# The first attention item's norms moved into the scan's last unit, its projections between the last sums, and the keys kept in one tile

## The chip, the cores and the metric

The kernel runs on 8 cores of one Trainium2 chip. Each core gets two of the 16 images and runs the same program; no data pass between cores. The metric is device time in microseconds of the slowest core, from one launch. Engines are named as in the profile: PE (TensorE), DVE (VectorE), ACT (ScalarE), POOL (GpSimd), SP (SyncE, which issues the DMAs here).

## The reference

Four blocks follow each other on images of 32 x 32 tokens with 96 channels: a focal modulation block, a gated convolution block, a selective scan in four directions with 16 states, and shifted-window attention with an MLP. The change lies at the border of the last two. Cut to what matters:

```
y  = scan(x) + D*x, four directions merged     # last scan tile -> sums -> merge -> tokens
x  = layer_norm(y) * ln_weight + ln_bias       # "scan norm"
h  = layer_norm(x, ln1)                        # "norm 1"
q, k, v = windows(roll(h)) @ qkv_w.T + qkv_b   # 16 windows of 64 tokens, 6 heads of 16
a  = softmax(q*scale @ k + rel + mask) @ v     # per window and head
x2 = x + roll_back(a @ proj_w.T + proj_b)
out = x2 + gelu(layer_norm(x2, ln2) @ w1 + b1) @ w2 + b2
```

## The kernel before

**The scan.** A core's work is 2 images x 3 channel blocks = 6 units (`UNITS`) of 16 states, so 96 tiles (`TILES96`) of 128 partitions (4 directions x 32 channels) x 1024 positions. For each tile PE spreads a row of B into PSUM (`fill`, L1236), DVE multiplies it with dt*x (`times_b`, L1465), ACT makes the decay (`exp`, L1364), DVE scans (L1476), POOL multiplies the state with C (L1545), and PE adds the state to the sum in PSUM banks 0 and 1 with an identity product (`summation`, L1279). For every fourth tile POOL makes the product with B instead (L1533). The order on each engine is the order of the Python code; engines meet by semaphores. PE sums a tile four tiles late (`LAG`), so behind the last `fill` it still has the sums of tiles 90 to 95. The state of the last tile is weighted by DVE (L1503). Then ACT and DVE bring the sums into token order (L1444, L1509: `sums`, `y_out`), PE merges the directions (`merge`, L1256), ACT copies, PE turns into tokens (`tokens`, L1267), ACT copies into `xw`.

**The window block.** Its 4 items (`ITEMS`) are the halves of the images: items 0 and 1 come from image 0, whose tokens are in `xw` long before the scan ends; items 2 and 3 come from image 1. `pipeline` runs steps v = 0, 1, 2, ...; in step v the item v-1 has its norms (`at(1)`), item v-2 its projections (`at(2)`, `in_unit` on PE, `yT_out` and `q_out` on ACT, `in_out` on DVE), item v-3 its attention (`at(3)`), item v-4 its output projection and MLP (`at(4)`). A step has six units (`IN_UNITS`): turn, q0, q1, k0, k1, v for the projections, each behind the eviction of the one before, since all use PSUM bank 6 (`in_ps`). PE fills the gaps of a step with identity products (`keep_warm`, L197): six in each unit of a step that has no attention in it, one where it has.

PE, ACT and DVE begin at v = 2. Item 0's norms (v = 1) are written out apart: on DVE the statistics of the scan norm (L133 to L140) behind L1503, the rest behind `y_out`. POOL makes the inverse root (L145) and the affine of the scan norm (L2021, L2023). Step 2 waits on PE until the tokens of all items are out (`scan.evacuated`).

**Queries and keys.** The six heads lie as three pairs in rows of 32. Queries and keys are each in two tiles of 96 x 512, even heads in one, odd heads in the other, with 16 of each 32 rows zero.

Of the kernel before, what the change touches and what calls it, by code (L numbers as in the profile page):

```python
# [1024 lines left out]
FILL_AT = TILES96 - 5  # L1025
# [98 lines left out]
def scan_tiles(ph, sc):  # L1124
# [3 lines left out]
    t.plain = sb("plain", [P, L])  # L1128
# [3 lines left out]
    t.rest, t.left, t.part = sb("rest", [P, L]), sb("left", [P, L]), sb("part", [P, 3, L], BF16)  # L1132
# [6 lines left out]
def selective_scan(nc, block, ph, d, k, x, sc, win, banks):  # L1139
# [6 lines left out]
    xs, dt, dx, left, part, rows = sc.xs[:, 0], sc.dt, sc.dx, sc.left, sc.part, sc.rows  # L1146
# [76 lines left out]
    def _(pe):  # L1223
# [135 lines left out]
        last.tensor = epilogue  # L1359

    @block.scalar
    def _(act):
# [49 lines left out]
        def step(t):  # L1412
# [46 lines left out]
    def _(dve):  # L1459
# [121 lines left out]
class WindowTiles:  # L1581
# [62 lines left out]
def window_block(nc, block, ph, d, k, x, win, banks, scan, out_stored):  # L1644
# [9 lines left out]
    probT_ps, value_ps, headsT_ps, in_ps, out_ps = (bank(n) for n in range(3, 8))  # L1654
# [9 lines left out]
    IN_UNITS = (("turn", 0), ("q", 0), ("q", 1), ("k", 0), ("k", 1), ("v", 0))  # L1664
# [48 lines left out]
    def _(pe):  # L1713
        def scores(m, t):
            u = m.buf(2)
            wait_earlier(pe, biased, pair(m, t - 1))
            if t == 0:
                pe.wait_ge(k_ready, part(m, 2, 1))
                pe.wait_ge(q_ready, part(m, 2, 1))
            for r in range(HP):  # L1720
                rows = slice(32 * r, 32 * r + 32)
                for tile in range(2):
                    for side in range(2):
                        cols = window(t, side)
# [104 lines left out]
        scan.tensor()  # L1829
        pe.wait_ge(w_loaded, 16 * 8)  # L1830
        pe.wait_ge(set_up, win.FILLS)
        pe.wait_ge(scan.evacuated, scan.all_read)
        pipeline(pe, step, ITEMS, 4, start=2)

    @block.scalar
    def _(act):
# [28 lines left out]
        def yT_out(m):  # L1865
# [3 lines left out]
            src = in_ps[0:C, :].rearrange("c (wi r w) -> c wi r w", r=WS, w=W)  # L1869
# [377 lines left out]
```

## Time and profile before

| what | us |
|---|---|
| median of 3 runs (lowest, highest) | 747.52 (742.10, 747.78) |
| the profiled execution | 746.21 |
| its span on core 7, the slowest | 744.4 |
| spans of the others | 733.6 to 741.0 |
| mean granted clock of PE, core 7 / others | 0.862 / 0.870 to 0.879 |

The span is read from core 7. The scan's last tile ends there at 592.0, the projections of item 0 run from 607.1 to 622.1, and the four steps with attention in them, v = 3 to 6, run from 622.1 to the end at 744.4, with the last MLP behind them. A clock of 1.00 in a row is 2.4 GHz on PE, 0.50 is 1.2 GHz.

### The profile page before, as it was taken

To read this page: it belongs to the slowest core of one execution; us is meant where nothing else is said; L and a number is where in the kernel's file an instruction comes from. 1 tells how busy PE (TensorE), PEld (TensorE's weight loads), DVE (VectorE), ACT (ScalarE), POOL (GpSimd) and SP (SyncE) were. 2 spreads that over 40 slices of the span, in tenths; PEclk is the share of its full clock that TensorE was granted. 3 is DMA by queue.
4 is the path that set the end of the run, shared out by engine and by line. 5 is a ranking of instruction groups with operands and counts; after the bars stand their busy time and mean duration, and the time that the engine had idled before them with its cause. 6 is when DMAs were issued, how large, how long until landed. Compare 5 with 4: busy or idle time off the path is not lost.

```text
span 744.4 us, 10522 instructions; the slowest of 8 cores (733.6 to 744.4 us)
## 1 busy us (share of the span) xinstructions
PE 592.9 (80%) x4132; PEld 321.1 (43%) x4132; DVE 520.0 (70%) x769; ACT 321.7 (43%) x427; POOL 359.4 (48%) x193
## 2 busy tenths in 40 slices
PE   1856449998837687979979976989978968998795
PEld 0555436663817522322332322332422446666564
DVE  3549924423267338999999999999999836577522
ACT  1249103332256054535936743746638232244331
POOL 4025033211000016799999996999999522121001
PEclk9986558997777699989999998999999898569969
DMA  6820170000102118942136980112121000000000
GB/s 156 234 55 4 31 214 2 0 1 0 55 1 52 36 52 198 246 101 87 59 89 158 218 200 20 55 31 55 29 56 28 1 0 2 1 1 13 11 1 22
DMA packets 28562, 47.94 MB, mean 64 GB/s; under 512 B 18089, under 2 KB 19330, under 8 KB 27586
## 3 DMA queue, kind: packets, MB, share of 16 engines
q1 hardware_dynamic: 28514, 47.27, 25.4%
q8 instruction: 33, 0.54, 0.3%
q14 instruction: 15, 0.12, 0.1%
HBM read 42.24 MB, written 5.01 MB: 63 GB/s over the span
## 4 chain that ended last, share of the span: by engine, by line
DVE 25%; issue 18%; PE 18%; ACT 2%; POOL 1%; DVEq 0%; ACTq 0%
DVE s_banks L1465 11%; DVE s_state L1476 8%; PE s_banks L1279 4%; PE s_banks L1772 2%; PE s_banks L1241 2%; PE s_banks L1799 2%; PE s_banks L197 2%; PE s_banks L1793 1%; PE s_banks L1743 1%; DVE s_c_rep L153 1%; PE s_banks L1733 1%; DVE w_bias L1625 1%; PE s_banks L1725 1%; PE s_banks L1236 1%; PE s_banks L1766 1%
## 5 line engine op out<-in xcount | busy, mean ns | idle before, releaser
L1545 POOL TENSOR_TENSOR s_state<-s_state,s_c_rep 128x1024 f32<-128x1024 f32 x95 | 222.1, 2359 | 24.9 <-DVE s_state L1476 24.8
L1279 PE MATMUL s_banks<-s_state,ident 128*128 128x512 f32 x384 | 189.7, 627 | 0.0
L1476 DVE TENSOR_TENSOR_SCAN s_state<-s_decay,s_banks 128x1024 f32<-128x1024 f32 x75 | 171.5, 2287 | 2.8 <-ACT s_decay L1364 0.3
L1279 PEld LDWEIGHTS s_banks<-s_state,ident 128*128 128x128 f32 x384 | 73.8, 198 | 104.1 <-issue 77.7
L1364 ACT ACTIVATE s_decay<-s_dt,s_a_neg 128x1024 f32<-128x1024 f32 x75 | 85.3, 1143 | 34.6 <-DVE s_state L1476 34.2
L1465 DVE TENSOR_TENSOR s_banks<-s_dx,s_banks 128x1024 f32<-128x1024 f32 x75 | 90.6, 1209 | 7.3 <-PE s_banks L1230 5.0
L1236 PE MATMUL s_banks<-s_rows,s_sel 96*128 96x512 bf16 x138 | 44.7, 408 | 35.2 <-DVE s_state L1476 35.2
L1364 ACT ACTIVATE s_banks<-s_dt,s_a_neg 128x1024 f32<-128x1024 f32 x21 | 23.5, 1118 | 81.9 <-DVE s_state L1476 81.8
L1236 PEld LDWEIGHTS s_banks<-s_rows,s_sel 96*128 96x128 bf16 x138 | 12.1, 103 | 87.8 <-DVE s_state L1476 62.9
L1533 POOL TENSOR_TENSOR s_b_rep<-s_dx,s_b_rep 128x1024 f32<-128x1024 f32 x21 | 49.4, 2353 | 0.0
L145 POOL TENSOR_TENSOR w_w_n_rstd<-w_w_n_var,minus_half 128x4 f32<-128x4 f32 x12 | 12.2, 1014 | 76.1 <-DVE w_w_n_var L140 76.1
L1476 DVE TENSOR_TENSOR_SCAN s_state<-s_banks,s_b_rep 128x1024 f32<-128x1024 f32 x21 | 47.6, 2265 | 0.0
L1518 POOL TENSOR_TENSOR s_left<-s_rest,s_part 128x1024 f32<-128x1024 f32 x2 | 4.3, 2130 | 83.0 <-ACT s_part L1364 83.0
L416 DVE COPY b_lev<-b_gel 32x512 f32<-32x512 f32 x51 | 30.4, 597 | 9.4 <-ACT b_gel L473 8.6
L1429 ACT ACTIVATE scan_y<-s_plain 32x1024 f32<-32x1024 f32 x20 | 30.5, 1526 | 0.4
L253 PE MATMUL b_ps<-b_lev,tw_chunk 96*32 96x64 f32 (+1 forms) x768 | 19.3, 276 | 12.1 <-DVE b_lev L416 6.1
L145 POOL TENSOR_TENSOR c_c_n_rstd<-c_c_n_var,minus_half 128x4 f32<-128x4 f32 x8 | 8.1, 1018 | 40.4 <-DVE c_c_n_var L140 40.4
L197 PE MATMUL s_banks<-ident 128*128 128x128 f32 x144 | 25.1, 307 | 0.0
L1241 PE MATMUL s_banks<-scan_xT,ident 96*32 96x512 f32 x96 | 24.9, 826 | 0.0
L1241 PE MATMUL s_banks<-scan_xT,scan_wc 96*32 96x512 f32 x96 | 23.2, 826 | 2.0 <-PEq L768 2.0
L1772 PE MATMUL s_banks<-s_c_rep 96*96 96x512 f32 x32 | 24.0, 841 | 0.9 <-ACT s_c_rep L1874 0.9
L197 PEld LDWEIGHTS s_banks<-ident 128*128 128x128 f32 x144 | 22.7, 222 | 2.9 <-issue 2.8
(225 smaller groups left out, 961.2 us busy)
## 6 DMA issues: line engine op xcount, KB each, us to landing
s_c_rep<-scratch_rows SPq DMA_DIRECT2D x120, 128.0 KB, 4.2
s_b_rep<-scratch_rows SPq DMA_DIRECT2D x84, 128.0 KB, 3.0
tw_chunk<-in_tw SPq DMA_DIRECT2D x5, 1152.0 KB, 16.3
tw_chunk<-in_tw SPq DMA_DIRECT2D x2, 1536.0 KB, 26.3
scratch_parts<-s_part SPq DMA_DIRECT2D x2, 768.0 KB, 4.7
scratch_rows<-s_rest SPq DMA_DIRECT2D x2, 512.0 KB, 3.3
x<-in_x SPq DMA_DIRECT2D x2, 384.0 KB, 3.9
scratch_mix<-b_acc SPq DMA_DIRECT2D x3, 256.0 KB, 3.0
```

The costliest lines, as they stand in the source:

```text
L197: nc.tensor.matmul(bank[:, 0:P], ident[:, :], ident[:, :], start=True, stop=True)
L416: last = copy(*spread_copy(lev[level + 1], gel[level], bank, c, s, FOCAL[level + 1][0] // 2))
L1236: return nc.tensor.matmul(out, sel[:, n % GROUP, :], rows[:, m, g, half(h)], start=True, stop=True)
L1241: last = nc.tensor.matmul(out[quadrant(o), :], weights(o), scan_half(xT[:, m], o, h), start=True, stop=True)
L1279: last = nc.tensor.matmul(ysum[:, half(h)], k.ident[:, :], state[:, t % RING, half(h)], start=(n == 0), stop=(n == NS - 1))
L1364: return nc.scalar.activation(dst, src, *a, **kw)
L1429: nc.scalar.activation(y[quadrant(o), v % DB, :].rearrange("p (r w) -> p r w", w=W), scan_view(sc.plain[quadrant(o), :], o), ACT.Copy).the ...
L1465: nc.vector.tensor_tensor(inputs[t % 2][:, :], dx[:, u % 2, :], inputs[t % 2][:, :], ALU.mult).then_inc(multiplied, 1)
L1476: nc.vector.tensor_tensor_scan(state[:, t % RING, :], factor, term, 0.0, ALU.mult, ALU.add).then_inc(scanned, 1)
L1533: nc.gpsimd.tensor_tensor(product, dx[:, t // NS % 2, :], product, ALU.mult).then_inc(pool_multiplied, 1)
L1545: nc.gpsimd.tensor_tensor(state[:, t % RING, :], state[:, t % RING, :], c_rep[:, n, :], ALU.mult).then_inc(weighted, 1)
L1772: nc.tensor.matmul(in_ps[0:C, :], (qw if kind == "q" else kw)[:, n * C:(n + 1) * C], yT[0:C, u, :], start=True, stop=True).then_inc(q_done ...
```

## The change

What it does, in four parts.

1. **Norms of item 0 inside the last unit.** DVE takes the statistics of the scan norm behind tile 80, its scaling behind tile 82, the statistics of norm 1 behind tile 91, its scaling behind tile 93. POOL takes the inverse roots behind tiles 81 and 91 and the affine behind tile 83. The centred tiles of both norms now lie in `left` and `plain`, which are free by then.
2. **Projections of item 0 between the last sums.** PE has the sums of tiles 92 and 93, the turn (bank 2), the sum of 94, q0 and q1 (banks 3, 4), the sum of 95, k (bank 5) and v (bank 3), and then the merge. No identity products stand between. Item 1's norms are on DVE and POOL behind the last tile and around `y_out`. The pipeline begins at v = 3; step 2 is gone.
3. **Keys in one tile.** All six heads' keys are one tile of 96 x 512; the odd heads' queries move to the other 16 rows of each 32. An item has one key product and one eviction instead of two, `v` moves up a unit, and the sixth unit is empty ("none").
4. **ACT's five fills** (L1641: zeros and ones in `vv`, `yT`, `aT`) start at tile 89 instead of 91.

PE around the end of the scan. Before, from the sums behind tile 93's to the first projections of item 0 (`s_state` sums, `s_fold` merge, `s_rest` tokens; L1760 is the turn, L1772 the q and k products, L197 identity products):

```order
L1236 MATMUL s_banks<-s_rows,s_sel 128x512 x2
L1279 MATMUL s_banks<-s_state,ident 128x512 x4
L1712 UNCONDITIONAL_BRANCH
L1279 MATMUL s_banks<-s_state,ident 128x512 x8
L1256 MATMUL s_banks<-scan_y,s_fold 32x512 x2
L1267 MATMUL s_banks<-ident,s_rest 128x96 x8
L1760 MATMUL s_banks<-ident,s_c_rep 96x128 x4
L197 MATMUL s_banks<-ident 128x128 x6
L1772 MATMUL s_banks<-s_c_rep 96x512
```

Now, from the same place (L1280 is the sum, L1776 the turn, L1785 q, L1789 k, L1797 v, L1733 the first scores):

```order
L1280 MATMUL s_banks<-s_state,ident 128x512 x4
L1776 MATMUL s_banks<-ident,s_plain 96x128 x4
L1280 MATMUL s_banks<-s_state,ident 128x512 x2
L1785 MATMUL s_banks<-s_c_rep 96x512 x2
L1280 MATMUL s_banks<-s_state,ident 128x512 x2
L1789 MATMUL s_banks<-s_c_rep 96x512
L1797 MATMUL s_banks<-s_c_rep 64x48 x16
L1257 MATMUL s_banks<-scan_y,s_fold 32x512 x2
L1268 MATMUL s_banks<-ident,s_rest 128x96 x8
L1733 MATMUL s_banks<-s_dt,s_c_rep 64x64 x12
L1776 MATMUL s_banks<-ident,s_plain 96x128 x4
```

The turn and four products of item 0 moved from behind the tokens to between and behind the last two sums, ahead of the merge, and the scores of item 0 stand directly behind the tokens.

DVE behind the last tile's weighting. Before (L153 scales, L1509 is `y_out`, L1951 the eviction of a key product):

```order
L1503 TENSOR_TENSOR s_state<-s_state,s_c_rep 128x1024
L1920 UNCONDITIONAL_BRANCH
L133 BN_STATS w_w_n_part<-xw 128x6 x4
L137 BN_AGGR w_w_n_moments<-w_w_n_part 128x2 x4
L140 TENSOR_SCALAR w_w_n_var<-w_w_n_moments 128x4
L1509 COPY scan_y<-s_banks 32x512 x4
L153 TENSOR_SCALAR s_c_rep<-xw,w_w_n_moments,w_w_n_rstd 128x96 x4
```

Now, from the last tile's scan (L1474) on (L1988 the eviction of the keys, L1995 of the values):

```order
L1474 SCALAR_TENSOR_TENSOR s_state<-s_decay,s_banks 128x1024
L1503 TENSOR_TENSOR s_state<-s_state,s_c_rep 128x1024
L133 BN_STATS w_w_n_part<-xw 128x6 x4
L137 BN_AGGR w_w_n_moments<-w_w_n_part 128x2 x4
L140 TENSOR_SCALAR w_w_n_var<-w_w_n_moments 128x4
L153 TENSOR_SCALAR s_left<-xw,w_w_n_moments,w_w_n_rstd 128x96 x4
L1512 COPY scan_y<-s_banks 32x512 x4
L1988 TENSOR_SCALAR s_dt<-s_banks,cols 96x512
```

Item 0's norms stand ahead of this piece, among the tiles, and item 1's scan norm ahead of `y_out`.

The diff, without renamed indices and the layout of the key weights:

```diff
-FILL_AT = TILES96 - 5
+FILL_AT = TILES96 - 7
+CENTER_AT, SCALE_AT, CENTER1_AT, SCALE1_AT = TILES96 - 16, TILES96 - 14, TILES96 - 5, TILES96 - 3
...
         def epilogue():
-            for t in range(TILES96, TILES96 + LAG):
-                for s in summed_at(t):
-                    summation(s)
...
-        last.tensor = epilogue
+        last.tensor, last.summation = epilogue, summation
...
     def _(act):
...
+        def tiles(first, end):
+            for t in range(first, end):
+                if not by_pool(t):
+                    times_b(t)
+                scan(t)
+                if t == BIAS_AT:
+                    win.prepare_bias(dve)
...
+        def weight_last():
+            t = TILES96 - 1
+            dve.wait_ge(scanned, TILES96)
+            nc.vector.tensor_tensor(state[:, t % RING, :], state[:, t % RING, :], c_rep[:, NS - 1, :], ALU.mult).then_inc(last_weighted, 1)
...
-        for t in range(TILES96):
-            if not by_pool(t):
-                times_b(t)
-            scan(t)
-            if t == BIAS_AT:
-                win.prepare_bias(dve)
-        t = TILES96 - 1
-        dve.wait_ge(scanned, TILES96)
-        nc.vector.tensor_tensor(state[:, t % RING, :], state[:, t % RING, :], c_rep[:, NS - 1, :], ALU.mult).then_inc(last_weighted, 1)
+        tiles(0, CENTER_AT + 1)
...
         def y_out():
...
-        last.vector = y_out
+        last.vector_tiles, last.weight_last, last.vector = tiles, weight_last, y_out
...
     def _(pool):
...
-        for t in range(TILES96):
-            step(t)
...
-    last.evacuated, last.weighted = evacuated, weighted
+        def tiles(first, end):
+            for t in range(first, end):
+                step(t)
...
+        tiles(0, CENTER_AT + 2)
+        last.pool_tiles = tiles
...
+    last.evacuated, last.weighted, last.scanned, last.parts_ready, last.y_ready = evacuated, weighted, scanned, parts_ready, y_ready
...
     def __init__(self, nc, ph, k, sc):
...
-        inputs, first_norms, last_norm, q_room = slots(0, INPUT_SLOTS), slots(INPUT_SLOTS, 9), slots(9, 12), slots(12, NS)
+        inputs, last_norm, q_room = slots(0, INPUT_SLOTS), slots(9, 12), slots(12, NS)
...
-        self.qw, self.kw = inputs.take([C, 2 * C]), inputs.take([C, 2 * C])
+        self.qw, self.kw = inputs.take([C, 2 * C]), inputs.take([C, C])
...
-        self.kT, self.prob = k_room.take([C, 2, 2, HALF]), prob_room.take([P, 2, SEG])
+        self.kT, self.prob = k_room.take([C, 2, HALF]), prob_room.take([P, 2, SEG])
...
-        rooms = (first_norms, first_norms, last_norm)
+        rooms = (Room(sc.left), Room(sc.plain), last_norm)
...
     def load_constants(self, sp, d):
...
-    probT_ps, value_ps, headsT_ps, in_ps, out_ps = (bank(n) for n in range(3, 8))
+    probT_ps, value_ps, headsT_ps, out_ps = bank(3), bank(4), bank(5), bank(7)
...
-    IN_UNITS = (("turn", 0), ("q", 0), ("q", 1), ("k", 0), ("k", 1), ("v", 0))
+    IN_UNITS = (("turn", 0), ("q", 0), ("q", 1), ("k", 0), ("v", 0), ("none", 0))
...
     def hidden_ps(m, n):
...
-    def first(lag):
...
-        return [Item(0, ITEMS)] if lag == 1 else []
...
+    item = lambda n: Item(n, ITEMS)
...
+    def in_bank(m, kind, n):
...
+        return bank({("turn", 0): 2, ("q", 0): 3, ("q", 1): 4, ("k", 0): 5, ("v", 0): 3}[kind, n] if m.n == 0 else 6)
...
     def _(sp):
...
-                pe.wait_ge(k_ready, part(m, 2, 1))
+                pe.wait_ge(k_ready, m.made())
...
-                                                q[rows, u, tile, cols], kT[rows, u, tile, cols], start=True, stop=True)
+                                                q[rows, u, tile, cols], kT[rows, u, cols], start=True, stop=True)
...
         def turn_probs(m, t):
...
+            if m.n == 0 and t == 0:
+                pe.wait_ge(v_ready, 1)
...
         def in_unit(m, kind, n):
...
+            out = in_bank(m, kind, n) if kind != "none" else None
...
-                wait_earlier(pe, v_ready, m.n)
+                if m.n == 0:
+                    pe.wait_ge(scan.scanned, TILES96 - 1)
+                elif m.n == 1:
+                    pe.wait_ge(scan.evacuated, scan.all_read)
+                else:
+                    pe.wait_ge(v_ready, m.n)
...
-                    last = nc.tensor.transpose(in_ps[0:C, j * P:(j + 1) * P], norm1.cen[:, u, j, :], k.ident[:, :])
+                    last = nc.tensor.transpose(out[0:C, j * P:(j + 1) * P], norm1.cen[:, u, j, :], k.ident[:, :])
...
+            elif kind == "q":
+                if n == 0:
+                    pe.wait_ge(yT_ready, m.made())
+                elif m.n == 0:
+                    pe.wait_ge(scan.scanned, TILES96)
+                else:
+                    pe.wait_ge(q_ready, part(m, 2, 0))
+                nc.tensor.matmul(out[0:C, :], qw[:, n * C:(n + 1) * C], yT[0:C, u, :], start=True, stop=True).then_inc(q_done, 1)
+            elif kind == "k":
+                if m.n:
+                    pe.wait_ge(q_ready, part(m, 2, 1))
+                nc.tensor.matmul(out[0:C, :], kw[:, :], yT[0:C, u, :], start=True, stop=True).then_inc(k_done, 1)
...
-                pe.wait_ge(k_ready, part(m, 2, 1))
+                if m.n:
+                    pe.wait_ge(k_ready, m.made())
+                else:
+                    pe.wait_ge(q_ready, 1)
...
-                        last = nc.tensor.matmul(in_ps[odd * WT:(odd + 1) * WT, w * C // 2:(w + 1) * C // 2],
+                        last = nc.tensor.matmul(out[odd * WT:(odd + 1) * WT, w * C // 2:(w + 1) * C // 2],
...
-            else:
-                before = {("q", 0): (yT_ready, m.made()), ("k", 0): (q_ready, part(m, 2, 1))}
-                pe.wait_ge(*before.get((kind, n), (q_ready if kind == "q" else k_ready, part(m, 2, 0))))
-                nc.tensor.matmul(in_ps[0:C, :], (qw if kind == "q" else kw)[:, n * C:(n + 1) * C], yT[0:C, u, :], start=True,
-                                 stop=True).then_inc(q_done if kind == "q" else k_done, 1)
...
         def project(m):
...
-        scan.tensor()
+        for t in (TILES96 - 4, TILES96 - 3):
+            scan.summation(t)
+        in_unit(item(0), "turn", 0)
+        scan.summation(TILES96 - 2)
...
-        pe.wait_ge(scan.evacuated, scan.all_read)
-        pipeline(pe, step, ITEMS, 4, start=2)
+        for n in range(2):
+            in_unit(item(0), "q", n)
+        scan.summation(TILES96 - 1)
+        in_unit(item(0), "k", 0)
+        in_unit(item(0), "v", 0)
+        scan.tensor()
+        pipeline(pe, step, ITEMS, 4, start=3)
...
     def _(act):
...
-            src = in_ps[0:C, :].rearrange("c (wi r w) -> c wi r w", r=WS, w=W)
+            src = in_bank(m, "turn", 0)[0:C, :].rearrange("c (wi r w) -> c wi r w", r=WS, w=W)
...
         def q_out(m, n):
...
-            nc.scalar.activation(q[:, m.buf(2), n, :], in_ps[0:C, :], ACT.Identity, bias=k.col("qb", n, 0, C),
+            if m.n == 0:
+                act.wait_ge(scan.weighted, TILES96 - 2)
+            nc.scalar.activation(q[:, m.buf(2), n, :], in_bank(m, "q", n)[0:C, :], ACT.Identity, bias=k.col("qb", n, 0, C),
...
         def mT_out(m):
...
-        step(first, range(SCAN_SCALE))
+        yT_out(item(0))
+        for n in range(2):
+            q_out(item(0), n)
...
-        step(first, range(SCAN_SCALE, STEPS))
...
-        pipeline(act, step, ITEMS, 4, start=2)
+        pipeline(act, step, ITEMS, 4, start=3)
...
         def in_out(m, kind, n):
...
-                dve.wait_ge(k_done, part(m, 2, n))
-                nc.vector.tensor_scalar(kT[:, u, n, :], in_ps[0:C, :], k.col("kb", n, 0, C), None, ALU.add).then_inc(k_ready, 1)
+                dve.wait_ge(k_done, m.made())
+                nc.vector.tensor_scalar(kT[:, u, :], in_bank(m, "k", 0)[0:C, :], k.col("kb", 0, 0, C), None, ALU.add).then_inc(k_ready, 1)
...
-                    src = in_ps[rows, 0:TILES * C].rearrange("p (w e) -> p w e", e=HD)
+                    src = in_bank(m, "v", 0)[rows, 0:TILES * C].rearrange("p (w e) -> p w e", e=HD)
...
-        dve.wait_ge(scan.weighted, win.NORMS_FREE)
-        step(first, range(SCAN_SCALE))
+        dve.wait_ge(scan.evacuated, scan.left(0))
+        scan_norm.center(dve, item(0), x[:, 0])
+        scan.vector_tiles(CENTER_AT + 1, SCALE_AT + 1)
+        dve.wait_ge(scan.parts_ready, B)
+        scan_norm.scale(dve, item(0), x[:, 0], weighted)
+        scan.vector_tiles(SCALE_AT + 1, CENTER1_AT + 1)
+        dve.wait_ge(x_ready, 1)
+        norm1.center(dve, item(0), x[:, 0])
+        scan.vector_tiles(CENTER1_AT + 1, SCALE1_AT + 1)
+        dve.wait_ge(scan.y_ready, DIRS * (B * DB - 1))
+        norm1.scale(dve, item(0), x[:, 0], in_turned)
+        scan.vector_tiles(SCALE1_AT + 1, TILES96)
+        scan.weight_last()
+        dve.wait_ge(scan.evacuated, scan.left(1))
+        scan_norm.center(dve, item(1), x[:, 1])
+        scan_norm.scale(dve, item(1), x[:, 1], weighted)
...
-        step(first, range(SCAN_SCALE, STEPS))
+        in_out(item(0), "k", 0)
+        dve.wait_ge(x_ready, 2)
+        norm1.center(dve, item(1), x[:, 1])
...
+        in_out(item(0), "v", 0)
+        norm1.scale(dve, item(1), x[:, 1], in_turned)
...
-        pipeline(dve, step, ITEMS, 4, start=2)
+        pipeline(dve, step, ITEMS, 4, start=3)
...
     def _(pool):
...
-                        pool.wait_ge(scan_norm.normed, m.made())
-                        nc.gpsimd.tensor_tensor(x[:, m.n], scan_norm.cen[:, m.buf(2)], wide(lnw), ALU.mult).then_inc(weighted, 1)
-                        pool.wait_ge(weighted, m.made())
-                        nc.gpsimd.tensor_tensor(x[:, m.n], x[:, m.n], wide(lnb), ALU.add).then_inc(x_ready, 1)
+                        affine(m)
...
+        def affine(m):
+            pool.wait_ge(scan_norm.normed, m.made())
+            nc.gpsimd.tensor_tensor(x[:, m.n], scan_norm.cen[:, m.buf(2)], wide(lnw), ALU.mult).then_inc(weighted, 1)
+            pool.wait_ge(weighted, m.made())
+            nc.gpsimd.tensor_tensor(x[:, m.n], x[:, m.n], wide(lnb), ALU.add).then_inc(x_ready, 1)
...
-        pipeline(pool, step, ITEMS, 4)
+        scan_norm.rsqrt(pool, item(0))
+        scan.pool_tiles(CENTER_AT + 2, SCALE_AT + 2)
+        affine(item(0))
+        scan.pool_tiles(SCALE_AT + 2, CENTER1_AT + 1)
+        norm1.rsqrt(pool, item(0))
+        scan.pool_tiles(CENTER1_AT + 1, TILES96)
+        scan_norm.rsqrt(pool, item(1))
+        affine(item(1))
+        norm1.rsqrt(pool, item(1))
+        pipeline(pool, step, ITEMS, 4, start=3)
...
 def head_pad(w):
...
-    out[..., :HD] = by_pairs(w)
+    pairs = by_pairs(w)
+    out[:, 0, :, :HD], out[:, 1, :, HD:] = pairs[:, 0], pairs[:, 1]
```

## Rows read from the trace of the kernel before

**Rows 1.** The page: the span, and two rows of 40 equal slices (busy tenths, granted clock).

```profile
span 744.4 us, 10522 instructions; the slowest of 8 cores (733.6 to 744.4 us)
...
PE   1856449998837687979979976989978968998795
...
PEclk9986558997777699989999998999999898569969
```

**Rows 2.** Windows, core 7: length, busy us by engine, then clock, DMA share, GB/s.

```profile
607.00:622.10 15.10, 14.97 (x119) 12.10 (x119) 5.69 (x26) 2.86 (x6) 3.74 (x4) 0.89 0.01 2
622.10:647.80 25.70, 22.90 (x221) 14.72 (x220) 16.55 (x55) 7.44 (x22) 4.33 (x5) 0.56 0.00 1
647.80:675.40 27.60, 27.23 (x259) 18.82 (x258) 17.98 (x65) 11.13 (x28) 6.00 (x6) 0.73 0.01 2
675.40:699.20 23.80, 21.16 (x260) 14.37 (x258) 13.84 (x39) 13.73 (x29) 2.00 (x2) 1.00 0.04 10
```

**Rows 3.** The same view, core 2: its step 3.

```profile
619.10:637.80 18.70, 14.17 (x219) 9.25 (x218) 15.76 (x54) 7.28 (x21) 4.38 (x5) 1.00 0.00 1
```

**Rows 4.** Timeline of DVE: start us, us, engine line op, [idle before it].

```profile
547.04 2.29 DVE L1476 TENSOR_TENSOR_SCAN s_state<-s_decay,s_banks 128x1024 f32<-128x1024 f32 x1
...
581.56 1.23 DVE L1465 TENSOR_TENSOR s_banks<-s_dx,s_banks 128x1024 f32<-128x1024 f32 x1 [1.57 <-PE s_banks L1236]
...
592.03 1.23 DVE L1503 TENSOR_TENSOR s_state<-s_state,s_c_rep 128x1024 f32<-128x1024 f32 x1
593.18 0.73 DVE L133 BATCH_NORM_STATS2 w_w_n_part<-xw 128x6 f32<-128x96 f32 x4
593.94 0.38 DVE L137 BATCH_NORM_AGGREGATE w_w_n_moments<-w_w_n_part 128x2 f32<-128x6 f32 x4
594.36 0.17 DVE L140 TENSOR_SCALAR w_w_n_var<-w_w_n_moments 128x4 f32<-128x4 f32 x1
...
597.34 2.82 DVE L1509 COPY scan_y<-s_banks 32x512 f32<-32x512 f32 x4 [2.81 <-PE s_banks L1279]
...
600.20 1.05 DVE L153 TENSOR_SCALAR s_c_rep<-xw,w_w_n_moments,w_w_n_rstd 128x96 f32<-128x96 f32 x4
...
616.04 0.75 DVE L1951 TENSOR_SCALAR s_dt<-s_banks,cols 96x512 f32<-96x512 f32 x1 [7.79 <-PE s_banks L1772]
...
621.22 1.12 DVE L1958 COPY s_c_rep<-s_banks 64x384 f32<-64x384 f32 x2
```

**Rows 5.** Timeline of POOL.

```profile
545.17 9.31 POOL L1545 TENSOR_TENSOR s_state<-s_state,s_c_rep 128x1024 f32<-128x1024 f32 x4
...
594.67 1.02 POOL L145 TENSOR_TENSOR w_w_n_rstd<-w_w_n_var,minus_half 128x4 f32<-128x4 f32 x1 [3.69 <-DVE w_w_n_var L140]
...
601.33 1.01 POOL L2021 TENSOR_TENSOR xw<-s_c_rep,w_lnw 128x384 f32<-128x384 f32 x1 [5.63 <-DVE s_c_rep L153]
```

**Rows 6.** Timeline of ACT.

```profile
607.78 1.49 ACT L1874 ACTIVATE s_c_rep<-s_banks,cols 96x192 f32<-96x192 f32 x4 [3.15 <-PE s_banks L1760]
```

**Rows 7.** Timeline of PE.

```profile
586.84 10.47 PE L1279 MATMUL s_banks<-s_state,ident 128*128 128x512 f32 x24
...
598.88 1.02 PE L1256 MATMUL s_banks<-scan_y,s_fold 128*32 128x512 f32 x2 [1.58 <-DVE scan_y L1509]
...
602.11 2.00 PE L1267 MATMUL s_banks<-ident,s_rest 128*128 128x96 f32 x16 [0.78 <-ACT s_rest L1364]
...
607.13 0.61 PE L1760 MATMUL s_banks<-ident,s_c_rep 128*96 128x128 f32 x4 [3.02 <-DVE s_c_rep L153]
...
614.98 1.02 PE L1772 MATMUL s_banks<-s_c_rep 96*96 96x512 f32 x2
...
619.47 1.14 PE L1766 MATMUL s_banks<-s_c_rep 97*64 97x48 f32 x32
...
622.07 0.50 PE L1725 MATMUL s_banks<-s_dt,s_c_rep 32*64 32x64 f32 x24
...
623.54 0.64 PE L1760 MATMUL s_banks<-ident,s_c_rep 128*96 128x128 f32 x4 [0.97 <-DVE s_c_rep L153]
```

More of the change, by code:

```diff
@@ L47 @@
                   ("fc1b", KH), ("gw", 1), ("gb", 1), ("g1b", 4), ("dtb", DB),
-                  ("alog", NT), ("a1w", 1), ("a1b", 1), ("qb", 2), ("kb", 2), ("a2w", 1), ("a2b", 1), ("m1b", KH)):
+                  ("alog", NT), ("a1w", 1), ("a1b", 1), ("qb", 2), ("kb", 1), ("a2w", 1), ("a2b", 1), ("m1b", KH)):
     COLS[_name] = (sum(n for _, n in COLS.values()), _n)
@@ L1127, in scan_tiles @@
     t.ds_sum, t.skip, t.fold = sb("ds_sum", [C, 1]), sb("skip", [C, C]), sb("fold", [P, 32])
-    t.plain = sb("plain", [P, L])
+    t.plain = sb("plain", [P, 1, L])
     t.sel, t.a_neg = sb("sel", [SROWS, GROUP, P], BF16), sb("a_neg", [P, NT])
@@ L1131, in scan_tiles @@
     t.xs, t.dt, t.dx = sb("xs", [P, 1, L]), sb("dt", [P, 2, L]), sb("dx", [P, 2, L])
-    t.rest, t.left, t.part = sb("rest", [P, L]), sb("left", [P, L]), sb("part", [P, 3, L], BF16)
+    t.rest, t.left, t.part = sb("rest", [P, L]), sb("left", [P, 1, L]), sb("part", [P, 3, L], BF16)
     t.rows = sb("rows", [SROWS, B, NS // GROUP, L], BF16)
@@ L1145, in selective_scan @@
     ds_sum, skip, sel, a_neg, one = sc.ds_sum, sc.skip, sc.sel, sc.a_neg, sc.one
-    xs, dt, dx, left, part, rows = sc.xs[:, 0], sc.dt, sc.dx, sc.left, sc.part, sc.rows
+    xs, dt, dx, left, part, rows = sc.xs[:, 0], sc.dt, sc.dx, sc.left[:, 0], sc.part, sc.rows
     rest, c_rep, decay = sc.rest, sc.c_rep, sc.decay
@@ L1425, in step @@
                 act.wait_ge(summed, NS * u)
-                out(ysum[:, :], sc.plain[:, :], ACT.Copy).then_inc(drained, 1)
+                out(ysum[:, :], sc.plain[:, 0], ACT.Copy).then_inc(drained, 1)
             for v, o in ordered_at(t):
                 act.wait_ge(drained, v + 1)
-                nc.scalar.activation(y[quadrant(o), v % DB, :].rearrange("p (r w) -> p r w", w=W), scan_view(sc.plain[quadrant(o), :], o),
+                nc.scalar.activation(y[quadrant(o), v % DB, :].rearrange("p (r w) -> p r w", w=W), scan_view(sc.plain[quadrant(o), 0], o),
                                      ACT.Copy).then_inc(y_ready, 1)
@@ L1585 @@
     INPUTS_FREE = TILES96 - NS + INPUT_SLOTS
-    NORMS_FREE = TILES96 - NS + 9
     def __init__(self, nc, ph, k, sc):
@@ L1687, in hidden_ps @@
     def hidden_ps(m, n):
-        return (out_ps, in_ps, probT_ps)[n] if m.n == ITEMS - 1 else out_ps
-    def first(lag):
-        return [Item(0, ITEMS)] if lag == 1 else []
+        return (out_ps, bank(6), probT_ps)[n] if m.n == ITEMS - 1 else out_ps
+    item = lambda n: Item(n, ITEMS)
+    def in_bank(m, kind, n):
+        return bank({("turn", 0): 2, ("q", 0): 3, ("q", 1): 4, ("k", 0): 5, ("v", 0): 3}[kind, n] if m.n == 0 else 6)
     @block.sync
@@ L2192, in lay_out @@
     qkv, qkvb = p["L3_conv_qkv_w"].T, p["L3_conv_qkv_b"]
-    for name, v in (("qb", qkvb[:C]), ("kb", qkvb[C:2 * C])):
-        v = head_pad(v[None])[0]
-        put(name, v[:C], 0)
-        put(name, v[C:], 1)
+    qb = head_pad(qkvb[None, :C])[0]
+    put("qb", qb[:C], 0)
+    put("qb", qb[C:], 1)
+    put("kb", qkvb[C:2 * C])
     wbc, sel, pick = np.zeros((C, P), f), np.zeros((3, DIRS, GROUP, GROUP, P), f), np.zeros((P, DIRECT + C_DIRECT, P), f)
@@ L2222, in lay_out @@
         "lnw": p["L2_conv_ln_weight"][None], "lnb": p["L2_conv_ln_bias"][None],
-        "q_w": head_pad(qkv[:, :C]), "k_w": head_pad(qkv[:, C:2 * C]), "v_w": by_pairs(qkv[:, 2 * C:]).reshape(C, C), "v_b": by_pairs(qkvb[None, 2 * C:]).reshape(1, C),
+        "q_w": head_pad(qkv[:, :C]), "k_w": qkv[:, C:2 * C], "v_w": by_pairs(qkv[:, 2 * C:]).reshape(C, C), "v_b": by_pairs(qkvb[None, 2 * C:]).reshape(1, C),
         "aproj_b": p["L3_conv_proj_b"][None],
```

## The prediction

> **What bounds the kernel now.** I read the page first, then the windows by stage, then the timelines around the border of scan and window block. The page gives a span of 744.4 us on the slowest core and a PE clock that sits at full speed through the scan and falls twice in the window block [rows 1]. The reader is to see in the windows that no engine does anything needed for most of the 15.1 us of step 2: PE is busy 14.97 us, but mostly with identity products, DVE 5.7, ACT 2.9, POOL 3.7 [rows 2]. It is one item's chain of products and evictions, run alone. The steps behind it are dense: in step 4 PE is busy 27.23 of 27.60 us. In step 3 the clock decides: 25.7 us on core 7 at a granted clock of 0.56, 18.7 us on core 2 at 1.00 [rows 2, 3].
>
> In the scan the limit is DVE, whose tiles follow each other without a gap but for one of 1.57 us, where it waits for PE's fill of tile 93 [rows 4]. Behind the last fill the limit is PE: the 24 records from 586.84 are 12 products, two for each of the tiles 90 to 95, 10.47 / 6 = 1.745 us a tile, and `y_out` waits 2.81 us for the last of them [rows 7, 4]. Tokens of items 0 and 1 are older than all this; item 0 waits for the end of the scan only by where its code stands.
>
> The sum is made against the profiled execution, 746.2 us with a span of 744.4; the median of the runs shown is 1.3 us above it.
>
> **Part 1, norms inside the scan.** A norm's statistics cost DVE 0.73 + 0.38 + 0.17, with gaps 1.35 us (593.18 to 594.53), its scaling 1.05 [rows 4]. Two norms are 4.80 us, all of it on the engine that sets the scan's end. The first scaling also waits for POOL: its four weightings from 545.17 are tiles 80 to 83, 2.33 us each, so tile 81's ends at 549.8, and the root of 1.02 ends at 550.9 [rows 5]; DVE has finished tile 82 at 549.3 and the statistics put ahead of it make that 550.7 [rows 4], with the hand-over a wait of 0.4. POOL also gets two affines of about 1.0 each [rows 5], behind tile 83, while DVE is 2.8 us later than before, so its backlog grows little. Against this, the gap of 1.57 goes: the statistics behind tile 91 take its time, since PE's fill comes no later. DVE's end moves by 4.80 + 0.4 - 1.57 = **+3.6 us**; L1503 starts at 595.7 and ends at 596.9. Bounds: +3.2 (no wait for POOL), and +8.3 if besides each scaling is held by one whole POOL instruction (2 x 2.33). I take the low end, as each scaling in the rows takes 1.05 us with POOL idle beside it and none stands beside a long POOL instruction.
>
> The Trainium skill, "GPSIMD Engine Reference", section "Specifications", has the SBUF interfaces of GpSimd and VectorE shared, with contention when DVE runs a two-port mode or has two SBUF inputs. No row here has a scaling beside a long POOL instruction, so it isn't shown; by the rule the shift would be nearer its upper bound.
>
> **Part 2, PE between the sums.** Tile 93 starts on DVE at 581.56 [rows 4] and is 3.5 long, so it ends at 585.0; with all but the last scaling in front of it, it now ends 1.35 + 1.05 + 0.4 + 1.35 - 1.57 = 2.6 later, at 587.6; its successor's fill ends near 588.2. The sums of 90 to 93 take 4 x 1.745, to 595.2; the turn 0.61, to 595.8; the sum of 94 to 597.6. ACT's move of the turned item, 1.49 us [rows 6], lies beside this sum. q0 and q1 are about 1.0 each at full clock [rows 7], to 599.6; the sum of 95 to 601.3, against 597.3 before; k to 602.3, v (1.14) to 603.4. Meanwhile DVE does item 1's statistics (596.9 to 598.3), POOL the root (1.02), DVE the scaling, to about 600.9: ahead of `y_out`, so it costs nothing while the sums end at 601.3; without that cover it would cost up to 2.6.
>
> `y_out` runs from 601.3 to 604.1, its first half is there at 602.7, so the first merge waits for v and starts at 603.4 instead of 598.88. From merge to end of tokens it took 602.11 + 2.00 - 598.88 = 5.2 us [rows 7]; of it 0.4 was a wait on `y_out`: now 4.8, to 608.2. The copies into `xw` end some 0.5 later.
>
> On DVE behind `y_out`: the eviction of k, 0.75, to 604.9; item 1's statistics, to 606.3; the two copies of v, 1.12, beside POOL's root, to 607.4; the scaling to 608.5 [rows 4]. So the first scores start at 608.2 (before 622.07) and item 1's turn at 608.8 (before 623.54) [rows 7]: 13.9 and 14.7 us earlier. Step 3's second unit needs both; I take **-14.5 us**. The weights' loads and the five fills are long done by then; moving the fills two tiles up costs nothing, as ACT has idle time between its decays; without that, up to 1.5.
>
> **Part 3, keys in one tile.** In the steps 3, 4 and 5 one product and one eviction of 0.75 go, and v moves to the unit before. The product is 1.0 us at full clock [rows 7], so near 2.0 at half. Below: nothing, where a step hangs on the attention's own chain of scores, DVE and ACT, as step 3 may (PE busy 22.90 of 25.70). Above: 2.0 + 2.0 + 1.0 = 5.0, as PE fills step 4 entirely [rows 2]. I take 2.0 for step 4, 0.8 for step 3, 0.7 for step 5: **-3.5 us**.
>
> Step 2's identity products go with it at no cost of their own: what they could have bought is the clock behind them.
>
> **Sum.** The shift of part 1 is inside the -14.5. 746.2 - 14.5 - 3.5 = 728.2; with the 1.3 us of the median **729.5 us**. Its own range, with the two parts' bounds: -14.5 becomes -9.8 at the upper bound of part 1, part 3 is 0 to -5.0; both together 724 to 735 or so, and with a low-clock stretch in step 3 gone or not (7.0 us between the two cores) 721 to 739.
>
> **The rivals.**
> *The clock moves in (736).* The merges and tokens leave PE with gaps just ahead of step 3, which used to have 15 us of full PE ahead of it. Even so step 3 of core 7 ran at 0.56. On a core like core 2 it would now run so and take up to 7.0 us more [rows 2, 3]. Then the gain is 18 - 7 = 11. Against it: core 7, the slowest, has that loss already. The Trainium skill, "TensorE: Matmul & The Clock Gate", section "HAM oscillation — how this bites in real kernels", says that idle gaps of PE send it back to half rate and the next work starts cold; the trace agrees that step 3 differs by 7.0 us between the two levels, and by this rule the time would be this rival's 736. Chance 0.20.
> *The scan pays more (735).* Each scaling waits for a POOL instruction, or POOL's affines delay the weighting so that PE sums late and fills late: +4.7 on part 1. For: DVE has no slack and POOL has its four long instructions in a row. Chance 0.15.
> *The clock is kept (722).* Step 3 begins with PE work already in hand and stays at full clock on the slowest core too: another 7 us gained. Chance 0.10.
> *The projections don't lie between the sums (742).* A wait in PE's order (turn on the norm, q0 on ACT's move) holds back the sums: then the 15 us come back as a drain that is 10 longer. Against: every producer above has 1 us or more in hand. Chance 0.04.
> *Slower (above 755).* PE falls to half clock for the whole of steps 3 to 5, with no identity products left to lift it. Step 5 has 21 us of PE work at full clock in its 23.8 [rows 2], so at half it would grow by about 18; with step 4's 27 at 0.73 growing by 8, the loss of 26 outweighs the gain of 18: 755. It decides once the low stretch is longer than both steps 3 and 4; before, it ended inside step 4. Chance 0.02.
>
> **How the numbers follow.** The forecast has 0.49, its time is the sum's. A measurement of this kernel tells about 1%, 7.5 us, from no change: faster is below 740.0. Forecast, kept clock, dearer scan and the moved clock lie there, less a few per cent of the last two: 0.92. Same 0.06, slower 0.02. The range leaves out the last two rivals and the ends of the others: 720 to 739.
>
> **What would show it.** In the new profile: no idle products between tokens and scores; the last weighting (L1503) 3.6 us later and the 1.57 us gap gone; the first merge 7.7 us behind the start of L1503 instead of 6.9; the first scores about 12.5 us behind the start of L1503, where 30.0 us lay before; 24 records of q and k products instead of 32, and steps 4 and 5 each 1 to 2 us shorter. It would be wrong if the scan's last unit had new gaps on DVE at tiles 83 to 95, or if step 3 on every core took over 25 us.

## The result: 9.5 us faster, half of the gain that was forecast

| what | before | now |
|---|---|---|
| median of the runs, us | 745.40 (4 runs, 742.10 to 747.78) | 735.95 (4 runs, 735.01 to 738.11) |
| profiled execution, us | 746.21 | 735.9 |
| its span, core 7 | 744.4 | 733.8 |
| spans of the other cores | 733.6 to 741.0 | 720.8 to 732.5 |

The ratio is 0.9878 with a 95% interval of 0.9834 to 0.9922: faster by 1.2%. A fourth run of before, made with the new ones, moved its median from 747.52 to 745.40. The measured 735.95 lies inside the range of 720 to 739, but the forecast gain was 18.0 us and the measured one is 9.45.

The page of the changed kernel, its first line and the row of the granted clock:

```profile
span 733.8 us, 10361 instructions; the slowest of 8 cores (720.8 to 733.8 us)
...
PEclk9985557998595869999999999899996899979969
```

There are 161 instructions fewer (identity products, four key products, their loads and evictions), which answers to [rows 1]. Where the time went is told by the windows of the changed kernel, core 7, cut at tile 80's start, the end of the gap described below, the start of the last weighting (L1503), and the first scores of the steps 3, 4, 5 and 6 (columns as in [rows 2]):

```profile
544.64:577.45 32.81, 22.64 (x50) 7.73 (x52) 30.85 (x28) 13.71 (x12) 28.30 (x15) 0.74 0.13 37
577.45:609.49 32.04, 26.96 (x77) 10.37 (x78) 31.69 (x29) 14.70 (x17) 21.59 (x10) 1.00 0.04 10
609.49:620.74 11.25, 10.27 (x65) 5.04 (x63) 9.75 (x33) 5.40 (x9) 4.04 (x4) 1.00 0.01 1
620.74:637.68 16.94, 13.22 (x215) 9.05 (x214) 13.58 (x47) 7.78 (x21) 3.92 (x4) 1.00 0.01 2
637.68:665.49 27.81, 25.85 (x258) 18.41 (x257) 18.13 (x67) 11.39 (x30) 6.11 (x7) 0.75 0.01 1
665.49:688.91 23.42, 20.30 (x257) 14.33 (x257) 13.10 (x38) 13.75 (x29) 2.00 (x2) 1.00 0.04 10
688.91:733.80 44.89, 31.26 (x281) 23.88 (x280) 15.29 (x51) 11.38 (x25) 4.03 (x4) 0.85 0.05 14
```

And the same kernel as before, core 7, from tile 80's start to L1503 and from there to the first scores:

```profile
538.91:592.03 53.12, 45.10 (x114) 16.17 (x114) 51.06 (x30) 26.72 (x24) 45.87 (x20) 0.90 0.11 30
592.03:622.07 30.04, 24.25 (x149) 16.26 (x148) 14.22 (x57) 7.38 (x14) 7.75 (x8) 0.94 0.00 1
```

The balance of core 7, now against before:

| stretch | before | now | difference |
|---|---|---|---|
| start to tile 80 | 538.91 | 544.64 | +5.7 |
| tile 80 to L1503 | 53.12 | 64.85 | +11.7 |
| L1503 to the first scores | 30.04 | 11.25 | -18.8 |
| step 3 | 25.7 | 16.9 | -8.7 |
| step 4 | 27.7 | 27.8 | +0.1 |
| step 5 | 23.8 | 23.4 | -0.4 |
| step 6 to the end | 45.2 | 44.9 | -0.3 |
| sum | 744.4 | 733.8 | -10.6 |

The first row is not the change's work: nothing in front of tile 80 was moved, and where a core stands there varies by some 13 us from core to core in the profiled execution of the changed kernel (its first held instruction, below, starts at 536.50 on core 4 and at 549.24 on core 7). Over the eight cores tile 80 starts at 535.0 to 544.2 before and at 531.9 to 544.6 now, with medians of 538.5 and 538.9. Of step 3's 8.7, 7.0 are what core 7 alone had lost to the clock before [rows 2, 3]; on the other seven cores the step took 18.6 to 18.7, against which it is 1.7 shorter. What is left for the change on core 7 is +11.7 - 18.8 - 1.7 + 0.1 - 0.4 - 0.3 = -9.4.

That this is so near the 9.45 between the medians is chance. From tile 80's start to the end of the span, the other cores gained less than core 7: six of them 6.2 to 7.8 us and core 5 9.7, where core 7 gained 16.3 with its clock. The median of the eight spans went from 734.9 to 728.2, 6.7 us. Before, core 7 also had the longest border (30.04, the others 28.65 to 29.82). The interval of the ratio, some 6 to 12 us, holds both figures; the balance is that of core 7 alone.

**The term that was missed is in the scan.** The timeline of DVE, changed kernel, core 7, shows the norms among the tiles (start us, us, engine line operation; each group is four instructions except L140, a single one):

```profile
548.09 0.71 DVE L133 BATCH_NORM_STATS2 w_w_n_part<-xw 128x6 f32<-128x96 f32 x4
548.83 0.38 DVE L137 BATCH_NORM_AGGREGATE w_w_n_moments<-w_w_n_part 128x2 f32<-128x6 f32 x4
549.24 1.75 DVE L140 TENSOR_SCALAR w_w_n_var<-w_w_n_moments 128x4 f32<-128x4 f32 x1
...
557.95 3.15 DVE L153 TENSOR_SCALAR s_left<-xw,w_w_n_moments,w_w_n_rstd 128x96 f32<-128x96 f32 x4
...
577.45 1.23 DVE L1463 TENSOR_TENSOR s_banks<-s_dx,s_banks 128x1024 f32<-128x1024 f32 x1 [1.63 <-PE s_banks L1237]
...
591.15 1.52 DVE L140 TENSOR_SCALAR w_w_n_var<-w_w_n_moments 128x4 f32<-128x4 f32 x1
...
599.49 3.06 DVE L153 TENSOR_SCALAR s_plain<-xw,w_w_n_moments,w_w_n_rstd 128x96 f32<-128x96 f32 x4
...
609.49 1.23 DVE L1503 TENSOR_TENSOR s_state<-s_state,s_c_rep 128x1024 f32<-128x1024 f32 x1
...
611.81 0.17 DVE L140 TENSOR_SCALAR w_w_n_var<-w_w_n_moments 128x4 f32<-128x4 f32 x1
613.10 1.05 DVE L153 TENSOR_SCALAR s_left<-xw,w_w_n_moments,w_w_n_rstd 128x96 f32<-128x96 f32 x4 [1.12 <-POOL w_w_n_rstd L145]
```

The statistics and their aggregation cost 0.71 and 0.38, as before [rows 4]. But L140, which adds a constant to 4 numbers in each partition, took 1.75 and 1.52 instead of 0.17, and the scalings 3.15 and 3.06 instead of 1.05. The same instructions for item 1, behind the scan, took 0.17 and 1.05. The timeline of POOL, changed kernel, core 7, has what stood beside each of the four long ones:

```profile
548.61 2.35 POOL L1536 TENSOR_TENSOR s_b_rep<-s_dx,s_b_rep 128x1024 f32<-128x1024 f32 x1
...
557.96 2.35 POOL L1548 TENSOR_TENSOR s_state<-s_state,s_c_rep 128x1024 f32<-128x1024 f32 x1
...
590.30 2.35 POOL L1548 TENSOR_TENSOR s_state<-s_state,s_c_rep 128x1024 f32<-128x1024 f32 x1
...
599.65 2.35 POOL L1548 TENSOR_TENSOR s_state<-s_state,s_c_rep 128x1024 f32<-128x1024 f32 x1 [1.09 <-DVE s_state L1474]
```

The first ends at 550.96 and the L140 beside it at 550.99; the third ends at 592.65 and its L140 at 592.67. The second ends at 560.31; one of the four scaling instructions beside it is the 2428 ns of the last view below, and what is left of the group behind 560.31 is 0.8 us. In the fourth pair the group's first instruction ran at 0.30 us, and the second, from 599.71, took 2.36, to 602.07, where POOL's ended at 602.00. In each case the long TENSOR_SCALAR ends 0.01 to 0.09 us behind POOL's instruction. The excess is 1.58 + 1.35 + 2.10 + 2.01 = **7.0 us** on the engine that sets the scan's end. All eight cores show it: L140 from 1.72 to 1.75 and from 1.52 to 1.53, L153 from 3.14 to 3.15 and from 3.05 to 3.06. The durations of L153 in the changed kernel, core 7 (min/median/max ns), put the held instruction in numbers:

```profile
L153 DVE TENSOR_SCALAR c_c_n_cen<-x,c_c_n_moments,c_c_n_rstd x32: 317/324/330, 112.9 to 176.5; 128x96 f32<-128x96 f32 x32
...
L153 DVE TENSOR_SCALAR s_left<-xw,w_w_n_moments,w_w_n_rstd x16: 316/323/2428, 557.9 to 655.9; 128x96 f32<-128x96 f32 x16
L153 DVE TENSOR_SCALAR s_plain<-xw,w_w_n_moments,w_w_n_rstd x16: 305/324/2357, 599.5 to 662.0; 128x96 f32<-128x96 f32 x16
```

Only the maxima of the two groups that have a member among the tiles are long, and by the sums of 3.15 and 3.06 it is one instruction in each; the medians are those of before.

This is a rule of the Trainium skill, "SBUF — State Buffer", section "Who interferes with whom": VectorE and GpSimd share a pair of ports as an exclusive lock, held for a whole instruction, and an operation such as `tensor_scalar` in its two-port mode blocks until a GpSimd instruction that began first has ended. The trace agrees, with the four pairs above, and it shows the rule for 4 elements a partition as for 96; which instruction began first it doesn't settle for the second pair, where POOL's record starts 0.01 us behind DVE's. The tiles' own instructions aren't touched: their product and scan stay at 1.21 and 2.29 beside POOL, as before. Nor are L133 and L137.

**The kernel before had such a hold already.** Behind tile 52 DVE adds the mask to the bias of the attention, four instructions of one shape that read two tiles of SBUF each. The durations (min/median/max ns), and POOL's timeline beside them, kernel before, core 7:

```profile
L1625 DVE TENSOR_TENSOR w_bias<-w_bias,w_mask x4: 553/556/5135, 448.3 to 454.2; 128x384 f32<-128x384 f32 x4
...
448.32 2.33 POOL L1533 TENSOR_TENSOR s_b_rep<-s_dx,s_b_rep 128x1024 f32<-128x1024 f32 x1
450.62 2.35 POOL L1545 TENSOR_TENSOR s_state<-s_state,s_c_rep 128x1024 f32<-128x1024 f32 x1
```

The first of the four, from 448.25, took 5.13 us instead of 0.55 and ended 0.41 behind the second of POOL's two instructions; on the other cores it took 5.93 to 5.98. On core 2, too, it ended 0.42 behind the last of POOL's instructions that follow each other without a gap. It is another operation than the norms', but it told before the change that DVE can be held beside POOL in the scan, and for longer than one POOL instruction.

### The profile page after: what moved, and what is told of

It reads as the page before. It is cut to its first block, busy times and chain, and to the rows that moved or that the text cites. A ratio compares the mean times of both kernels' runs of the same rounds, so it can differ in the third digit from the quotient of the medians.

```text
span 733.8 us, 10361 instructions; the slowest of 8 cores (720.8 to 733.8 us)
## 1 busy us (share of the span) xinstructions
PE 574.7 (78%) x4052; PEld 308.4 (42%) x4052; DVE 524.2 (71%) x765; ACT 322.1 (44%) x427; POOL 359.4 (49%) x193
## 4 chain that ended last, share of the span: by engine, by line
DVE 29%; issue 19%; PE 11%; ACT 4%; POOL 0%; DVEq 0%; ACTq 0%
DVE s_banks L1463 12%; DVE s_state L1474 10%; PE s_banks L1825 2%; PE s_banks L1242 1%; PE s_banks L1819 1%; PE s_banks L1280 1%; DVE w_bias L1631 1%; DVE w_peak L1969 1%; DVE s_c_rep L1965 1%; PE s_banks L1753 1%; DVE s_c_rep L1971 1%; ACT s_c_rep L1926 1%; PE s_banks L1733 1%; DVE w_w_n_part L133 1%; ACT s_decay L1362 1%
## 5 line engine op out<-in xcount | busy, mean ns | idle before, releaser
L1280 PE MATMUL s_banks<-s_state,ident 128*128 128x512 f32 x384 | 191.2, 630 | 0.9 <-POOL s_state L1548 0.9
L1474 DVE TENSOR_TENSOR_SCAN s_state<-s_decay,s_banks 128x1024 f32<-128x1024 f32 x75 | 171.5, 2287 | 2.8 <-ACT s_decay L1362 0.3
L1280 PEld LDWEIGHTS s_banks<-s_state,ident 128*128 128x128 f32 x384 | 74.7, 200 | 106.0 <-issue 81.6
L1237 PEld LDWEIGHTS s_banks<-s_rows,s_sel 96*128 96x128 bf16 x138 | 11.7, 101 | 94.7 <-DVE s_state L1474 71.2
L1474 DVE TENSOR_TENSOR_SCAN s_state<-s_banks,s_b_rep 128x1024 f32<-128x1024 f32 x21 | 47.6, 2266 | 0.0
L253 PE MATMUL b_ps<-b_lev,tw_chunk 96*32 96x64 f32 (+1 forms) x768 | 21.7, 309 | 9.4 <-DVE b_lev L416 5.6
L253 PEld LDWEIGHTS b_ps<-b_lev,tw_chunk 96*32 96x32 f32 (+1 forms) x768 | 20.2, 171 | 10.6 <-issue 6.0
L416 ACT COPY b_lev<-b_gel 32x512 f32<-32x512 f32 x33 | 20.7, 627 | 0.5
L2000 DVE TENSOR_TENSOR xw<-xw,s_banks 128x384 f32<-128x384 f32 x8 | 4.4, 552 | 22.7 <-PE s_banks L1825 20.2
```

The lines of the kernel that those rows point to most:

```text
L253: last = nc.tensor.matmul(out[c * H:(c + 1) * H, g * B * W:(g + 1) * B * W], tile[:, ch, :], src[0:rows, ch, :, n * step:n * step + W], st ...
L416: last = copy(*spread_copy(lev[level + 1], gel[level], bank, c, s, FOCAL[level + 1][0] // 2))
L1237: return nc.tensor.matmul(out, sel[:, n % GROUP, :], rows[:, m, g, half(h)], start=True, stop=True)
L1280: last = nc.tensor.matmul(ysum[:, half(h)], k.ident[:, :], state[:, t % RING, half(h)], start=(n == 0), stop=(n == NS - 1))
L1474: nc.vector.tensor_tensor_scan(state[:, t % RING, :], factor, term, 0.0, ALU.mult, ALU.add).then_inc(scanned, 1)
```

## The experiments

No kernel but the two was run on the chip. What follows is read from the two traces, and the causes are inferred from what coincides in them, not isolated. Three comparisons inside the traces stand in for experiments:

- *The same instructions with and without POOL beside them* (item 0 against item 1, above). The forecast's reading was 0.17 and 1.05 in both places, with one POOL instruction per scaling as the upper bound. Measured: 1.5 to 1.8 and 3.1 where POOL runs, 0.17 and 1.05 where it doesn't, on eight cores. It speaks for the lock between DVE and POOL, and against a cost of the new place in memory (`left` and `plain`), since item 1's scaling, also into `left`, took 1.05.
- *Step 3 at the same clock* (core 2 before, both cores 7 and 2 now). Expected from the keys: 0.8 us; measured 18.7 to 16.9, 1.8 or, from unrounded starts, 1.7. Not all of it is the keys'. DVE starts on the first scores 0.70 us behind their start (621.44 against 620.74), where on core 2 before it was 1.42 (620.56 against 619.14), because item 1's norm stood longer in its way. The 0.72 stays on DVE up to the scaling behind the first key eviction; the other 1.0 comes behind it, where the second key eviction was.
- *The border with and without step 2.* L1503 to the first scores, 30.04 to 11.25, where 12.5 had been reckoned. On the eight cores it took 28.65 to 30.04 before and 11.25 or 11.26 now.

Not tried, though they would settle what is open: item 0's scaling on ACT, or with POOL kept from starting beside it; the norms behind the last tile with the projections left between the sums; the keys in one tile alone.

## Why the prediction was half right

**Part 1, norms inside the scan: mis-sized, by 8.1 us.** Forecast +3.6, measured +11.7 (over all cores 51.5 to 53.2 us became 64.7 to 65.3). Its terms:

| term | forecast | measured |
|---|---|---|
| the norms themselves | +4.80 | +4.8 |
| held by POOL | 0 (bound +4.66) | +7.0 |
| wait for POOL's root | +0.4 | none seen |
| gap of 1.57 at tile 93 | -1.57 | -1.57, and one of 1.63 at tile 88 came |
| sum | +3.6 | +11.9 (11.7 measured) |

The upper bound of the text counted the two scalings and not the two L140: "each scaling is held by one whole POOL instruction". The value was taken at the low end because the rows of these instructions had POOL idle beside them; the row of L1625 in the same trace, an instruction held for over 4.5 us, was passed over, and so was the prediction's own sentence that by the rule on shared interfaces the shift would be nearer its upper bound. The measured +11.7 lies above that bound of +8.3 too. The rival "the scan pays more (735)" had the mechanism, with chance 0.15, but its price was 4.7 where 8.1 were paid. That its 735 meets the measured 735.95 is luck: 729.5 with the errors of this section would be 738.1, and the median of before moved down by 2.1 in the meantime.

Two sums of the working don't come out: from its own bounds the middle range is 728 to 738, not 724 to 735, and the rival of a drain "10 longer" is 739.5, not 742. Its sign of being wrong, a new gap on DVE at tiles 83 to 95, did appear on core 7.

The gap moved instead of going. The timeline of PE, changed kernel, core 7, shows how it came:

```profile
557.94 1.03 PE L1237 MATMUL s_banks<-s_rows,s_sel 96*128 96x512 bf16 x2 [5.68 <-DVE s_state L1474]
558.77 3.62 PE L1280 MATMUL s_banks<-s_state,ident 128*128 128x512 f32 x4
...
569.62 7.37 PE L1280 MATMUL s_banks<-s_state,ident 128*128 128x512 f32 x12
576.82 0.60 PE L1237 MATMUL s_banks<-s_rows,s_sel 96*128 96x512 bf16 x2
```

PE sat idle for 5.68 us, waiting for DVE's scan of tile 82, which the norm and its hold had pushed back by 2.8; at the same place before it was idle for 2.85. Behind it the sum of one tile took 3.62 us, twice the 1.745 of full speed, and the windows from 558 on have the clock at 0.50:

```profile
554.00:558.00 4.00, 0.06 (x1) 0.06 (x2) 3.90 (x4) 2.27 (x3) 3.36 (x3) 0.81 0.00 0
558.00:562.00 4.00, 4.00 (x6) 1.40 (x6) 4.00 (x5) 1.07 (x1) 2.31 (x1) 0.50 0.00 0
562.00:566.00 4.00, 1.42 (x3) 0.13 (x2) 3.97 (x3) 2.06 (x2) 2.63 (x2) 0.50 0.37 113
566.00:570.00 4.00, 3.21 (x9) 0.71 (x10) 3.97 (x3) 0.00 (x0) 3.92 (x3) 0.50 0.05 18
570.00:574.00 4.00, 4.00 (x6) 1.65 (x6) 3.96 (x4) 3.76 (x4) 4.00 (x3) 0.55 0.00 0
```

Partly at half clock, the first sums of the unit took 7.37 for three tiles, the fill behind them was there at 577.42 only, and DVE waited 1.63 us. Before, cores 0 to 4 had a gap of 1.22 to 1.64 us at this same tile 88, without a norm among the tiles; core 7 had its one at tile 93, and cores 5 and 6 had none. Now all eight have it at tile 88, with 1.52 to 2.03. On core 2 before, PE's half clock (0.50 from 553 to 557) came behind an idle time of 2.84 us. So such a gap needs no norm, the term of -1.57 was a reading of core 7 alone, and whether the norm's idle time brought the gap to tile 88 on core 7 isn't shown.

**Part 2, the border: right, and 1.3 us better.** From L1503 to the first scores 11.25 instead of 12.5. The timeline of PE, changed kernel, core 7:

```profile
600.08 7.03 PE L1280 MATMUL s_banks<-s_state,ident 128*128 128x512 f32 x16
606.95 0.60 PE L1776 MATMUL s_banks<-ident,s_plain 128*96 128x128 f32 x4
608.49 1.98 PE L1280 MATMUL s_banks<-s_state,ident 128*128 128x512 f32 x4 [0.94 <-POOL s_state L1548]
610.31 1.88 PE L1785 MATMUL s_banks<-s_c_rep 96*96 96x512 f32 x4
612.02 1.88 PE L1280 MATMUL s_banks<-s_state,ident 128*128 128x512 f32 x4
613.74 1.02 PE L1789 MATMUL s_banks<-s_c_rep 96*96 96x512 f32 x2
614.70 1.14 PE L1797 MATMUL s_banks<-s_c_rep 97*64 97x48 f32 x32
615.76 1.05 PE L1257 MATMUL s_banks<-scan_y,s_fold 128*32 128x512 f32 x2
...
620.74 0.50 PE L1733 MATMUL s_banks<-s_dt,s_c_rep 32*64 32x64 f32 x24
```

The order and every duration are those of the forecast. With DVE held at 599.49, PE had less to catch up: it waited 0.94 us for POOL's weighting of tile 94, and the merge started 6.3 us behind L1503, where 7.7 were reckoned. So a little of part 1's loss was given back here. `y_out` on DVE started at 614.06, right behind item 1's scaling: the cover of 0.4 us that the forecast had was used up, at a cost of 0.1 us to the sums' end at 613.9.

**Part 3, the keys: 3.5 forecast, 2.3 seen in the steps from 3 on.** Step 3 gained 1.7, of it 1.0 where the key work was (forecast 0.8), step 5 0.4 (0.7), step 4 nothing (2.0). Step 4 had been called PE's entirely, so a product and an eviction less should have shown. PE's busy time fell, from 27.23 to 25.85 [rows 2], and the step's length didn't: 27.6 to 27.8. At a clock of 0.75 PE was idle for 2.0 us in it, and the timeline of PE, changed kernel, core 7, has these waits:

```profile
638.93 1.09 PE L1776 MATMUL s_banks<-ident,s_plain 128*96 128x128 f32 x4 [0.74 <-DVE s_plain L153]
...
657.23 0.68 PE L1753 MATMUL s_banks<-s_c_rep,w_probT 128*64 128x34 f32 x12 [0.28 <-ACT w_probT L1881]
...
660.13 0.68 PE L1753 MATMUL s_banks<-s_c_rep,w_probT 128*64 128x34 f32 x12 [0.50 <-ACT w_probT L1881]
...
662.64 2.92 PE L1825 MATMUL s_banks<-s_c_rep 128*128 128x96 f32 x24 [0.44 <-ACT s_c_rep L1926]
```

They add up to the 2.0. Its first half, up to the scores at 651.73, is 14.05 us with the wait for DVE's scaling, against 13.47 before; its second half, where the key product went, is 13.76 against 14.22, and there PE now waits for ACT. The step that failed is the reading of a busy share as a bound: with less to do, PE waited for DVE and ACT.

**The clock.** The rival "the clock is kept (722)" came true in its mechanism: step 3 of core 7 ran at 1.00, in 16.94 us instead of 25.7. It gave core 7 its 7 us, and that same core was 5.7 late at tile 80. The other seven cores had had step 3 at 1.00 before as well, so whether the change keeps the clock up is not shown by this one core. The rival "the clock moves in" did not: the border had a clock of 1.00, and PE was busy 10.27 of 11.25 us in it, since the projections fill what used to be gaps. By the rule of "TensorE: Matmul & The Clock Gate", section "HAM oscillation — how this bites in real kernels", in the Trainium skill, that idle gaps bring PE to half rate, this is what one would expect, and the trace agrees here and at 558; my reading, that merges and tokens leave gaps, overlooked that the products stand among them.

**The total.** The forecast stands at -18.0, the change on core 7 at -9.4: of the 8.6 between them 8.1 are part 1, of which the border gave 0.7 back (11.25 from L1503 to the scores, against the 12.5 of the working less the 0.6 by which its total of 14.5 was taken above 13.9), and 1.2 was missing in the steps 3 to 6. An estimate from these rows for the same change with its four TENSOR_SCALAR unheld is 6.3 to 7.0 less, 729 to 730; no run shows it.

## What to carry to other kernels

Work that is put into the gap of another engine's schedule has the price of its new neighbours, not the price of the place that it comes from: look for rows of the same instruction with the same engine busy beside it, and where none exists, for any instruction whose longest duration stands far above its median beside that engine, as L1625 does here. Failing both, reckon with the whole neighbouring instruction for each one that could be held. Count every such instruction, the smallest too: an L140 of 0.17 us took 1.5 to 1.8 here. And look at all cores before a gap or a clock of the slowest one is made a term of the sum. Filling a serial border with the next stage's products paid in full here; making the steps behind it shorter paid in part.

## What the runs showed of the hardware that had not been expected

- A TENSOR_SCALAR of DVE on 4 elements a partition took 1.75 us instead of 0.17, ending within 0.03 us of the end of POOL's 2.35 us TENSOR_TENSOR that had begun 0.63 us ahead of it. Of four scaling instructions in a row, one was held for 2.4 us and the others ran at 0.32.
- In the same stretch BATCH_NORM_STATS2 (0.71 for four), BATCH_NORM_AGGREGATE (0.38) and TENSOR_TENSOR_SCAN (2.29) kept their durations beside POOL.
- A DVE TENSOR_TENSOR on two tiles of SBUF, 0.55 us by itself, took 5.13 us beside two POOL instructions in a row, and 5.93 to 5.98 on the other cores.
- A step of the pipeline, 27.7 us long with PE busy for 98% of it, did not get shorter when PE's busy time fell by 1.4 us; PE waited 2.0 us for DVE and ACT in it instead.
